# A graph layer in fp32 on one core: new planner constants, row pieces behind blocks, S and the last row in quarters

## The chip, the cores and the metric

The kernel runs on one core of a Trainium2 chip. The metric is the device time of one execution in microseconds; the kernel before takes 1051.52 us, the median of three runs (1050.91 to 1052.48). The profile shown was taken from one execution of 1051.63 us.

The engines are TensorE (PE; its weight loads are PEld), VectorE (DVE), ScalarE (ACT), GpSimd (POOL) and SyncE (SP), which here only issues transfers. Each runs its own instructions in order and waits on semaphores for the others.

## The reference, cut to what matters

```python
h = jnp.maximum(_layernorm(x, axis=-1), 0.0)          # x: (8192, 128)
A_hat = adj + jnp.eye(adj.shape[0])                   # adj: (8192, 8192), fp32
d_inv_sqrt = jnp.sum(A_hat, axis=1) ** (-0.5)
A_norm = d_inv_sqrt[:, None] * A_hat * d_inv_sqrt[None, :]
out = relu(A_norm @ (h @ W.T))                        # W: (128, 128)
return x + out
```

`adj` has 256 MB. A row's degree needs the whole row, and the matmul needs the degrees of its columns before it can use them. The kernel uses the symmetry of the scaling: with S = d * h (scaled rows of h), a result row is relu(d * ((A_hat @ S) @ W.T)) + x.

## The kernel before, in words

The 8192 rows are cut into 16 strips of 512 rows, and `adj` into 16 x 16 blocks of 512 x 512 (1 MB each). Block (i, j) is strip i, column j. S has 16 columns too, column j being 512 rows of h scaled by their degrees. A block (i, j) can be multiplied once it has landed, transposed, and column j of S is there; that is four matmuls of 128 x 512 outputs (line 679; each runs as two passes, so eight instructions), accumulated in one of seven PSUM banks over the blocks of strip i that come in a session.

A strip's row sums come from two sources. Blocks (i, 0) to (i, i+3) (the band, `BANDS`) are loaded transposed, once, and serve the row sums and the matmul: VectorE adds two halves (line 572), folds them (576) and adds them to the strip's sums (581, or 584 for the first one), TensorE adds over partitions with a vector of ones (the "mix", line 692). The rest of the strip, columns past the band, is loaded as whole rows ("far" pieces, line 460), which ScalarE sums (534) and VectorE folds into a far total (611, 615); these blocks are loaded again later, transposed ("again"). 178 blocks are loaded first, 78 far and 78 again, some 334 MB. On the diagonal block POOL adds the identity (481).

From sums to S: mix on TensorE, degree on VectorE (625), factor, scale and bias on POOL (511 to 518), and four operations on ScalarE that write S[g] (546), 128 rows each. TensorE waits for all four by one semaphore, `s_ready`.

All loads go through places of 1 MB ("slots", 18). SP issues them in order, each when its place is free: the former content summed and multiplied. Sessions that must give up their bank are parked in SBUF (540) or merged there (638). When a strip has all 16 blocks, its sum is gathered into `total` (649), multiplied with W.T (703), scaled and passed through relu (554), added to x (630) and stored (496).

The order of everything is written out by a planner (`Plan`), which runs through the kernel in steps of 0.1 us with constants for every cost: `US_MB` us a MB, `US_LAND` to landing, `US_BLOCK` a block, and so on. Each engine's instructions are emitted in the planner's order, so what it thinks of the rates decides which blocks stand ahead of a mix in TensorE's queue. Its choice of the next load is at lines 150 to 189: a block whose column of S is known, if fewer than `BACKLOG` such blocks are ahead and at least `LEAST` columns of it are known; else a far row piece of the present strip; and only when those are all issued, the band's blocks whose column is not known:

```python
if not (r and (g == G or ahead < BACKLOG[g])):
    if g < G and far_left[g]:
        r = far_left[g][0]
    elif g < G and [b for b in near_left[g] if ready[b] is None]:
        r = Load("first", g, [b for b in near_left[g] if ready[b] is None][0], 0, B)
```

Of the kernel before, what the change touches and what calls it, by code (L numbers as in the profile page):

```python
# [9 lines left out]
P = 128  # L10
SUB = 4
B = P * SUB
BANDS = (3,) * 16
SLOTS = 18
# [22 lines left out]
class Plan:  # L37


    def __init__(self, G):  # L40
# [33 lines left out]
        t, step = 8.0, 0.1  # L74
# [4 lines left out]
        dve_jobs += [(t, 0.4, "far", h) for h in range(G) if not far_left[h] and h < 2]  # L79

# [26 lines left out]
        def may(what, arg):  # L107
# [6 lines left out]
            if what == "scale":  # L114
                return normal_at.get(arg, 1e9) <= t
            return True

# [6 lines left out]
        while len(self.blocks) < G * G or dve_jobs or act_jobs or pe_jobs or pool_jobs or holder:  # L124
# [25 lines left out]
            if dma <= t and None in slot_busy:  # L150
                while g < G and not (near_left[g] or far_left[g]):
                    g += 1
                ahead = len(units) + sum(ready[self.loads[x[0]].column] is not None for x in waiting) + sum(
                    self.loads[n].block and ready[self.loads[n].column] is not None for _, n in flight)
# [5 lines left out]
                for k, (kind, i) in enumerate(choice):  # L160
                    left = again_left[i] if kind == "again" else near_left[i]
                    known = [b for b in left if ready[b] is not None]
                    if known and ((kind, i) == run or len(known) >= min(len(left), LEAST[g])):
                        r = Load(kind, i, known[0], 0, B)
# [6 lines left out]
                if r and r.block and ready[r.column] is None and slot_busy.count(None) < KEEP_FREE:  # L171
                    r = None
                if r:
                    left = {"far": far_left, "again": again_left, "first": near_left}[r.kind][r.strip]
                    left.remove(r if r.kind == "far" else r.column)
                    if r.block and ready[r.column] is not None:
# [23 lines left out]
            if dve <= t:  # L200
                job = pick(dve_jobs)
                if job:
# [3 lines left out]
                    if what == "add":  # L206
                        aux_free = dve + 0.3
                        put(dve + 1.0, "store", arg)
                    elif what == "degree":
                        aux_free = dve + 0.1  # L210
                        pool_jobs.append((dve + US_LAG, US_SCALE, "scale", arg))
# [22 lines left out]
            if act <= t:  # L234
                job = pick(act_jobs)
                if job:
# [24 lines left out]
            if pe <= t:  # L261
# [3 lines left out]
                if job:  # L265
# [4 lines left out]
                    if what == "mix":  # L270
                        dve_jobs.append((pe + US_LAG, US_DEGREE, "degree", arg))
# [454 lines left out]
```

## Time and profile before

| | before |
|---|---|
| time of three runs, us | 1051.52 (1050.91 to 1052.48) |
| time of the profiled execution, us | 1051.63 |
| its span, first to last instruction, us | 1049.8 |
| TensorE busy | 930.3 us (89%) |
| VectorE busy | 531.7 us (51%) |
| ScalarE busy | 210.8 us (20%) |
| POOL busy | 140.2 us (13%) |
| mean granted TensorE clock | 0.964 |
| moved by DMA | 363.37 MB (346 GB/s over the span) |

An engine's busy time is the time in which at least one of its instructions ran. The granted clock is a share of TensorE's full 2.4 GHz; 0.50 is the lower level, 1.2 GHz. A row of a sequence gives a start in us from the span's start, a duration, the engine, the line, the operation with its output and inputs, and in brackets how long the engine had been idle before it and what it had waited for. Runs of like instructions are merged into one row with a count. A MB is 1,048,576 bytes where a transfer is named, and 10^6 in rates.

### The profile page before, as it was taken

To read this page: it belongs to the slowest core of one execution; us is meant where nothing else is said; L and a number is where in the kernel's file an instruction comes from. 1 tells how busy PE (TensorE), PEld (TensorE's weight loads), DVE (VectorE), ACT (ScalarE), POOL (GpSimd) and SP (SyncE) were. 2 spreads that over 40 slices of the span, in tenths; PEclk is the share of its full clock that TensorE was granted. 3 is DMA by queue.
4 is the path that set the end of the run, shared out by engine and by line. 5 is a ranking of instruction groups with operands and counts; after the bars stand their busy time and mean duration, and the time that the engine had idled before them with its cause. 6 is when DMAs were issued, how large, how long until landed. Compare 5 with 4: busy or idle time off the path is not lost.

```text
span 1049.8 us, 7379 instructions
## 1 busy us (share of the span) xinstructions
PE 930.3 (89%) x2304; PEld 425.9 (41%) x2304; DVE 531.7 (51%) x806; ACT 210.8 (20%) x336; POOL 140.2 (13%) x201
## 2 busy tenths in 40 slices
PE   0016999849998899899999999999999999999997
PEld 0003444324443344444444444444444444444443
DVE  0325976359885697377783899878400100000001
ACT  6564013642123411311112100100000100000001
POOL 1111001120012101122010223430000100000001
PEclk9966999969999999899999999999999999999999
DMA  9999999999999999999898998888888998888301
GB/s 385 422 420 419 423 420 420 417 422 420 422 397 389 418 421 360 372 399 423 321 410 337 362 366 307 296 312 312 297 324 321 330 313 313 319 307 324 116 30 61
DMA packets 54598, 363.37 MB, mean 346 GB/s; under 512 B 6416, under 2 KB 6416, under 8 KB 16672
## 3 DMA queue, kind: packets, MB, share of 16 engines
q1 hardware_dynamic: 50688, 350.25, 85.1%
q0 software_dynamic: 3872, 12.65, 3.2%
q8 instruction: 19, 0.31, 0.1%
q14 instruction: 19, 0.16, 0.0%
HBM read 358.68 MB, written 4.19 MB: 346 GB/s over the span
## 4 chain that ended last, share of the span: by engine, by line
PE 65%; DMA 14%; issue 11%; DVE 4%; POOL 3%; SPq 2%; ACT 1%; ACTq 0%; POOLq 0%; DVEq 0%
PE acc L679 63%; DMA slot<-adj_t 8%; DMA slot<-adj 5%; DVE halves L572 2%; POOL slot L481 2%; PE aux L703 1%; DMA xg<-x 1%; DVE halves L576 1%; SPq L457 1%; SPq L460 1%; PE aux L692 1%; DVE parked L638 1%; POOL factor L511 1%; ACT S L546 0%; ACT slot L534 0%
## 5 line engine op out<-in xcount | busy, mean ns | idle before, releaser
L679 PE MATMUL acc<-slot,S 128*128 128x512 f32 x2048 | 905.7, 603 | 65.0 <-DMA slot<-adj_t 37.3
L679 PEld LDWEIGHTS acc<-slot,S 128*128 128x128 f32 x2048 | 393.5, 194 | 554.6 <-issue 535.0
L572 DVE TENSOR_TENSOR halves<-slot 128x1024 f32<-128x1024 f32 x178 | 219.0, 1230 | 59.4 <-DMA slot<-adj_t 58.9
L534 ACT ACTIVATE slot<-slot 128x1536 f32<-128x1536 f32 (+3 forms) x96 | 152.1, 1585 | 366.2 <-DMA slot<-adj 366.1
L649 DVE TENSOR_TENSOR total<-acc,parked 128x512 f32<-128x512 f32 x15 | 10.4, 692 | 212.6 <-PE acc L679 202.9
L581 DVE TENSOR_TENSOR S<-S,halves 128x512 f32<-128x512 f32 x162 | 114.9, 709 | 5.5
L576 DVE TENSOR_TENSOR halves<-halves 128x512 f32<-128x512 f32 x162 | 113.7, 702 | 5.5
L481 POOL TENSOR_TENSOR slot<-slot,ident 128x128 f32<-128x128 f32 x64 | 55.3, 892 | 256.0 <-DVE halves L572 256.0
L554 ACT ACTIVATE aux<-aux,factor 128x128 f32<-128x128 f32 x64 | 17.8, 341 | 271.3 <-PE aux L703 271.3
L546 ACT ACTIVATE S<-xg,bias,scale 128x128 f32<-128x128 f32 x64 | 26.3, 482 | 185.7 <-POOL bias L518 185.6
L692 PE MATMUL aux<-ones,S 128*128 128x1 f32 x128 | 16.1, 247 | 47.0 <-DVE S L581 47.0
L511 POOL TENSOR_TENSOR factor<-degree,minus_half 128x4 f32<-128x4 f32 x16 | 17.6, 1102 | 240.7 <-DVE degree L625 240.6
L611 DVE TENSOR_REDUCE far_total<-far_sums 128x4 f32<-128x12 f32 (+2 forms) x12 | 1.9, 159 | 79.0 <-ACT slot L534 79.0
L692 PEld LDWEIGHTS aux<-ones,S 128*128 128x128 f32 x128 | 17.5, 200 | 54.2 <-DVE S L581 47.0
L630 DVE TENSOR_TENSOR parked<-aux,parked 128x512 f32<-128x512 f32 x14 | 9.7, 692 | 54.2 <-ACT aux L554 54.2
L503 POOL TENSOR_TENSOR rstd<-variance,minus_half 128x4 f32<-128x4 f32 x16 | 22.9, 1433 | 104.9 <-DVE variance L603 104.9
L638 DVE TENSOR_TENSOR parked<-acc,parked 128x512 f32<-128x512 f32 x52 | 35.5, 684 | 0.2 <-PE acc L679 0.2
L492 POOL DMA_DIRECT2D parked<-x x14 | 7.6, 542 | 209.3 <-DVE total L649 209.3
L625 DVE TENSOR_TENSOR degree<-aux,far_total 128x4 f32<-128x4 f32 x16 | 2.6, 162 | 60.4 <-PE aux L692 60.3
L593 DVE BATCH_NORM_STATS2 stats<-xg 128x6 f32<-128x128 f32 x64 | 13.9, 278 | 31.9 <-DMA xg<-x 31.9
L703 PEld LDWEIGHTS aux<-w_t,total 128*128 128x128 f32 x128 | 16.7, 191 | 9.4 <-issue 9.4
L703 PE MATMUL aux<-w_t,total 128*128 128x128 f32 x128 | 16.9, 275 | 2.0 <-DVE parked L630 2.0
(30 smaller groups left out, 92.6 us busy)
## 6 DMA issues: line engine op xcount, KB each, us to landing
slot<-adj_t SPq DMA_DIRECT2D x256, 1024.0 KB, 8.3
slot<-adj SPq DMA_DIRECT2D x40, 1024.0 KB, 16.2
slot<-adj SPq DMA_DIRECT2D x44, 768.0 KB, 11.3
xg<-x POOLq DMA_DIRECT2D x17, 256.0 KB, 6.4
slot<-adj SPq DMA_DIRECT2D x8, 512.0 KB, 5.4
parked<-x POOLq DMA_DIRECT2D x14, 256.0 KB, 4.2
out<-parked POOLq DMA_DIRECT2D x14, 256.0 KB, 3.8
slot<-adj SPq DMA_DIRECT2D x4, 256.0 KB, 5.6
```

What stands on the lines that cost most here:

```text
L481: last = nc.gpsimd.tensor_tensor(out=own, in0=own, in1=ident[:], op=ALU.add)
L503: nc.gpsimd.tensor_tensor(out=rstd[:], in0=variance[:], in1=minus_half[:], op=ALU.pow).then_inc(rstd_ready, 1)
L511: nc.gpsimd.tensor_tensor(out=factor[:, g, :], in0=degree[:], in1=minus_half[:], op=ALU.pow).then_inc(factor_ready, 1)
L534: nc.scalar.activation(piece, piece, ACT.Copy, accum_out=far_sums[:, r.strip % 2, r.part, r.chunk:r.chunk + 1]).then_inc(far_summed, 1)
L546: last = nc.scalar.activation(S[:, g, s, :], xg[:, s, :], ACT.Relu, bias=bias[:, s:s + 1], scale=scale[:, s:s + 1])
L572: nc.vector.tensor_tensor(out=two[:], in0=slot[slots[n]][:, 0:2], in1=slot[slots[n]][:, 2:4], op=ALU.add).then_inc(halved, 1)
L576: nc.vector.tensor_tensor(out=two[:, 0], in0=two[:, 0], in1=two[:, 1], op=ALU.add).then_inc(folded, 1)
L581: nc.vector.tensor_tensor(out=row_sums(g), in0=row_sums(g), in1=two[:, 0], op=ALU.add).then_inc(row_added, 1)
L638: nc.vector.tensor_tensor(out=home, in0=acc[s["bank"]][:], in1=home, op=ALU.add).then_inc(merged_ready, 1)
L679: last = nc.tensor.matmul(acc[s["bank"]][:], S[:, r.column, t, :], slot[slots[n]][:, t], start=k == s["begin"] and t == 0, stop=k == s["en ...
L692: last = nc.tensor.matmul(aux[:, a:a + 1], row_sums(g)[:, a * P:(a + 1) * P], ones[:], start=True, stop=True)
L703: last = nc.tensor.matmul(aux[:, s * D:(s + 1) * D], total[:, s * P:(s + 1) * P], w_t[:], start=True, stop=True)
```

## The change

The planner's constants are new, and the time it starts from. `SLOTS` is 19, strip 0's band is five blocks wide instead of four. With `FAR_LAST` a strip's blocks with unknown columns are loaded ahead of its row pieces (unless the far part is empty). The planner's count of known blocks goes through `known`, which with `SOON = 0` is the same test as before. A column of S counts as ready 0.6 us after the start of its four operations; each of the four now signals, and TensorE waits ahead of each of a block's four matmuls for the quarter that it reads. The degree is planned when mix and far total are both there. One buffer of halves stays of two, and `total` lies in its second half. The last row's gather, projection, relu and add go by quarters through four PSUM banks, with a store from SP.

```diff
-BANDS = (3,) * 16
-SLOTS = 18
+BANDS = (4,) + (3,) * 15
+SLOTS = 19
+FAR_LAST = (1,) * 16
+SOON = 0
-US_MB = 2.8
-US_LAND = 2.2
+US_START, US_MB, US_LAND = 0.7, 2.52, 2.3
 US_BLOCK = 3.45
-US_FIRST, US_ADD, US_LAG = 2.1, 0.7, 0.2
-US_MIX, US_DEGREE, US_SCALE, US_HIDDEN, US_EYE = 1.0, 0.4, 1.7, 2.1, 2.1
+US_FIRST, US_ADD, US_LAG = 2.05, 0.75, 0.15
+US_MIX, US_DEGREE, US_SCALE, US_HIDDEN, US_EYE = 1.0, 0.3, 1.6, 1.8, 3.8
...
-        t, step = 8.0, 0.1
+        t, step = US_START, 0.1
...
+        def known(b):
+            return ready[b] is not None or SOON and not near_left[b] and not far_left[b]
...
-                    if g < G and far_left[g]:
+                    fresh = [b for b in near_left[g] if not known(b)] if g < G else []
+                    if g < G and far_left[g] and not (FAR_LAST[g] and fresh):
                         r = far_left[g][0]
-                    elif g < G and [b for b in near_left[g] if ready[b] is None]:
-                        r = Load("first", g, [b for b in near_left[g] if ready[b] is None][0], 0, B)
+                    elif fresh:
+                        r = Load("first", g, fresh[0], 0, B)
...
-                        ready[arg] = act + US_LAG
+                        ready[arg] = act - took + 0.6
...
-                        dve_jobs.append((pe + US_LAG, US_DEGREE, "degree", arg))
-                        if arg + 2 < G and not self.far_chunks[arg + 2]:
-                            dve_jobs.append((pe + 2 * US_LAG, 0.4, "far", arg + 2))
+                        mixed_at[arg] = pe + US_LAG
+                        if arg in far_at:
+                            dve_jobs.append((max(far_at[arg], mixed_at[arg]), US_DEGREE, "degree", arg))
...
-        halves = [sb(f"halves{k}", [P, 2, B]) for k in range(2)]
+        halves = sb("halves", [P, 2, B])
...
-        total = sb("total", [P, B])
+        total = halves[:, 1]
...
+        def projection(k, a):
+            return acc[final_banks[a]][:, 0:D] if k == G - 1 else aux[:, a * D:(a + 1) * D]
...
+            last_row = [e[1] for e in timeline if e[0] == "store"][-1]
+            sp.wait_ge(fin_ready, G)
+            sp.dma_start(out[last_row], x_out[G - 1]).then_inc(last_stored, 16)
...
                     for s in range(SUB):
-                        last = nc.scalar.activation(S[:, g, s, :], xg[:, s, :], ACT.Relu, bias=bias[:, s:s + 1],
-                                                    scale=scale[:, s:s + 1])
-                    last.then_inc(s_ready, 1)
+                        nc.scalar.activation(S[:, g, s, :], xg[:, s, :], ACT.Relu, bias=bias[:, s:s + 1],
+                                             scale=scale[:, s:s + 1]).then_inc(s_ready, 1)
...
-                    two = halves[rounds % 2]
-                    if halves_used[rounds % 2]:
-                        dve.wait_ge(row_added, halves_used[rounds % 2])
+                    if rounds:
+                        dve.wait_ge(row_added, rounds)
...
+                    if s["row"] in parked_rows and fins == G - 1:
+                        parked_there(dve, e[1])
+                        for a in range(SUB):
+                            at = slice(a * P, (a + 1) * P)
+                            nc.vector.tensor_tensor(out=total[:, at], in0=acc[s["bank"]][:, at],
+                                                    in1=parked[:, parked_rows.index(s["row"]), at],
+                                                    op=ALU.add).then_inc(total_ready if a == SUB - 1 else last_total, 1)
...
-                    pe.wait_ge(s_ready, r.column + 1)
                     there(pe, n)
                     if r.column == r.strip:
                         pe.wait_ge(eye_added, eye_no[n])
                     for t in range(SUB):
+                        pe.wait_ge(s_ready, SUB * r.column + t + 1)
                         last = nc.tensor.matmul(acc[s["bank"]][:], S[:, r.column, t, :], slot[slots[n]][:, t],
...
-                    pe.wait_ge(total_ready, fins + 1)
+                    in_parts = fins == G - 1 and e[1] in parked_rows
+                    if not in_parts:
+                        pe.wait_ge(total_ready, fins + 1)
                     if fins == 0:
                         pe.wait_ge(degree_ready, G)
                         pe.wait_ge(w_in, 16)
                     else:
                         pe.wait_ge(fin_ready, fins)
                     for s in range(SUB):
-                        last = nc.tensor.matmul(aux[:, s * D:(s + 1) * D], total[:, s * P:(s + 1) * P], w_t[:],
-                                                start=True, stop=True)
-                    last.then_inc(projected, 1)
+                        if in_parts and s < SUB - 1:
+                            pe.wait_ge(last_total, s + 1)
+                        elif in_parts:
+                            pe.wait_ge(total_ready, G)
+                        nc.tensor.matmul(projection(fins, s), total[:, s * P:(s + 1) * P], w_t[:],
+                                         start=True, stop=True).then_inc(projected, 1)
```

## Rows read from the trace of the kernel before

**Rows 1.** The page: engines; line groups with busy, mean ns, idle before.

```profile
PE 930.3 (89%) x2304; PEld 425.9 (41%) x2304; DVE 531.7 (51%) x806; ACT 210.8 (20%) x336; POOL 140.2 (13%) x201
...
L572 DVE TENSOR_TENSOR halves<-slot 128x1024 f32<-128x1024 f32 x178 | 219.0, 1230 | 59.4 <-DMA slot<-adj_t 58.9
...
L581 DVE TENSOR_TENSOR S<-S,halves 128x512 f32<-128x512 f32 x162 | 114.9, 709 | 5.5
```

**Rows 2.** TensorE's sequence, 0 to 620 us: start, us, what, idle before and releaser.

```profile
84.36 6.35 PE L679 MATMUL acc<-slot,S 128*128 128x512 f32 x8 [26.73 <-DMA slot<-adj_t]
...
94.95 98.89 PE L679 MATMUL acc<-slot,S 128*128 128x512 f32 x224 [3.46 <-ACT S L546]
...
224.38 6.31 PE L679 MATMUL acc<-slot,S 128*128 128x512 f32 x8 [10.59 <-DMA slot<-adj_t]
...
234.94 65.39 PE L679 MATMUL acc<-slot,S 128*128 128x512 f32 x146 [3.46 <-ACT S L546]
...
358.43 70.63 PE L679 MATMUL acc<-slot,S 128*128 128x512 f32 x160 [3.46 <-ACT S L546]
...
433.34 19.67 PE L679 MATMUL acc<-slot,S 128*128 128x512 f32 x40 [3.50 <-issue]
455.22 14.00 PE L679 MATMUL acc<-slot,S 128*128 128x512 f32 x32 [2.21 <-DVE parked L638]
```

**Rows 3.** Windows of 50 us: length, busy by engine, clock, DMA share, GB/s.

```profile
100.00:150.00 50.00, 50.00 (x118) 22.14 (x117) 43.01 (x57) 3.81 (x6) 2.46 (x2) 1.00 1.01 421
...
300.00:350.00 50.00, 46.08 (x110) 20.75 (x109) 34.27 (x53) 17.48 (x23) 11.25 (x14) 0.97 0.98 390
...
400.00:450.00 50.00, 46.50 (x110) 21.00 (x109) 26.39 (x44) 12.11 (x20) 7.51 (x11) 0.93 0.92 363
...
600.00:650.00 50.00, 49.29 (x121) 22.01 (x120) 46.35 (x77) 4.02 (x10) 16.28 (x20) 1.00 0.92 343
```

**Rows 4.** All engines' sequence in strip 1, 71 to 95 us.

```profile
71.82 1.91 ACT L534 ACTIVATE slot<-slot 128x2048 f32<-128x2048 f32 x1 [0.49 <-DMA slot<-adj]
...
74.05 0.17 DVE L615 TENSOR_SCALAR far_total<-far_total 128x4 f32<-128x4 f32 x1
...
91.53 0.16 DVE L625 TENSOR_TENSOR degree<-aux,far_total 128x4 f32<-128x4 f32 x1 [3.99 <-PE aux L692]
...
93.25 1.65 ACT L546 ACTIVATE S<-xg,bias,scale 128x128 f32<-128x128 f32 x4 [0.21 <-POOL bias L518]
```

**Rows 5.** The same view: last reduces of strips 5 and 6, and mix 6.

```profile
346.43 1.22 DVE L572 TENSOR_TENSOR halves<-slot 128x1024 f32<-128x1024 f32 x1
...
412.58 1.22 DVE L572 TENSOR_TENSOR halves<-slot 128x1024 f32<-128x1024 f32 x1
...
428.89 0.95 PE L692 MATMUL aux<-ones,S 128*128 128x1 f32 x8
```

**Rows 6.** Windows around the gap before 433.34 (clock is the third number from last).

```profile
433.34:438.00 4.66, 4.66 (x6) 2.08 (x7) 0.65 (x3) 3.87 (x6) 0.60 (x1) 0.51 1.01 425
```

**Rows 7.** Weight loads from 700 to 708 us, the first and last of 19.

```profile
700.07 0.19 PEld L679 LDWEIGHTS acc<-slot,S 128*128 128x128 f32 x1 [0.24 <-issue]
...
707.80 0.19 PEld L679 LDWEIGHTS acc<-slot,S 128*128 128x128 f32 x1 [0.24 <-issue]
```

**Rows 8.** All engines' sequence at the end, from the row before the last.

```profile
1040.07 1.05 PE L703 MATMUL aux<-w_t,total 128*128 128x128 f32 x8
...
1043.14 1.13 PE L703 MATMUL aux<-w_t,total 128*128 128x128 f32 x8 [2.02 <-DVE parked L630]
...
1044.31 1.11 ACT L554 ACTIVATE aux<-aux,factor 128x128 f32<-128x128 f32 x4 [2.04 <-PE aux L703]
...
1046.60 0.54 POOL L496 DMA_DIRECT2D out<-parked  x1 [2.75 <-DVE parked L630]
```

**Rows 9.** Transfers issued: count, KB each, median us to landing (the page).

```profile
slot<-adj SPq DMA_DIRECT2D x44, 768.0 KB, 11.3
```

More of the change, by code:

```diff
@@ L115, in may @@
                 return normal_at.get(arg, 1e9) <= t
-            return True
+            if what == "far":
+                return degrees >= arg - 1
+            return True
+        def known(b):
+            return ready[b] is not None or SOON and not near_left[b] and not far_left[b]
         def pick(jobs):
@@ L152, in __init__ @@
                     g += 1
-                ahead = len(units) + sum(ready[self.loads[x[0]].column] is not None for x in waiting) + sum(
-                    self.loads[n].block and ready[self.loads[n].column] is not None for _, n in flight)
+                ahead = len(units) + sum(known(self.loads[x[0]].column) for x in waiting) + sum(
+                    self.loads[n].block and known(self.loads[n].column) for _, n in flight)
                 r = None
@@ L175, in __init__ @@
                     left.remove(r if r.kind == "far" else r.column)
-                    if r.block and ready[r.column] is not None:
+                    if r.block and known(r.column):
                         run = (r.kind, r.strip)
@@ L208, in __init__ @@
                         put(dve + 1.0, "store", arg)
+                    elif what == "far":
+                        far_at[arg] = dve
+                        if arg in mixed_at:
+                            dve_jobs.append((max(dve, mixed_at[arg]), US_DEGREE, "degree", arg))
                     elif what == "degree":
                         aux_free = dve + 0.1
+                        degrees += 1
+                        if arg + 2 < G and not self.far_chunks[arg + 2]:
+                            dve_jobs.append((dve, 0.4, "far", arg + 2))
                         pool_jobs.append((dve + US_LAG, US_SCALE, "scale", arg))
@@ L372, in gcn_kernel @@
         stored = sem("stored")
+        last_stored = sem("last_stored")
         consts_ready = sem("consts_ready")
@@ L442, in parked_there @@
                 eng.wait_ge(merged_ready, merges.index(earlier[-1]) + 1)
+        final_banks = [b for b in range(NACC) if b != plan.sessions[gathers[-1]]["bank"]][:SUB]
+        def projection(k, a):
+            return acc[final_banks[a]][:, 0:D] if k == G - 1 else aux[:, a * D:(a + 1) * D]
         block = ctx.enter_context(nc.Block())
@@ L568, in _ @@
                     there(dve, n)
-                    two = halves[rounds % 2]
-                    if halves_used[rounds % 2]:
-                        dve.wait_ge(row_added, halves_used[rounds % 2])
-                    nc.vector.tensor_tensor(out=two[:], in0=slot[slots[n]][:, 0:2], in1=slot[slots[n]][:, 2:4],
+                    if rounds:
+                        dve.wait_ge(row_added, rounds)
+                    nc.vector.tensor_tensor(out=halves[:], in0=slot[slots[n]][:, 0:2], in1=slot[slots[n]][:, 2:4],
                                             op=ALU.add).then_inc(halved, 1)
@@ L575, in _ @@
                     if begun[g]:
-                        nc.vector.tensor_tensor(out=two[:, 0], in0=two[:, 0], in1=two[:, 1],
+                        nc.vector.tensor_tensor(out=halves[:, 0], in0=halves[:, 0], in1=halves[:, 1],
                                                 op=ALU.add).then_inc(folded, 1)
@@ L644, in _ @@
                     if fins >= 1:
-                        dve.wait_ge(projected, fins)
+                        dve.wait_ge(projected, SUB * fins)
                     dve.wait_ge(multiplied, s["end"] + 1)
-                    if s["row"] in parked_rows:
+                    if s["row"] in parked_rows and fins == G - 1:
                         parked_there(dve, e[1])
-                        nc.vector.tensor_tensor(out=total[:], in0=acc[s["bank"]][:],
+                        for a in range(SUB):
+                            at = slice(a * P, (a + 1) * P)
+                            nc.vector.tensor_tensor(out=total[:, at], in0=acc[s["bank"]][:, at],
+                                                    in1=parked[:, parked_rows.index(s["row"]), at],
+                                                    op=ALU.add).then_inc(total_ready if a == SUB - 1 else last_total, 1)
+                    elif s["row"] in parked_rows:
+                        parked_there(dve, e[1])
+                        nc.vector.tensor_tensor(out=total, in0=acc[s["bank"]][:],
                                                 in1=parked[:, parked_rows.index(s["row"]), :],
@@ L652, in _ @@
                     else:
-                        nc.vector.tensor_copy(total[:], acc[s["bank"]][:]).then_inc(total_ready, 1)
+                        nc.vector.tensor_copy(total, acc[s["bank"]][:]).then_inc(total_ready, 1)
                     fins += 1
```

52 lines of the change are left out of this document (29 added, 23 removed).

## The prediction

> **What bounds the kernel now.** I read the page's totals first, then TensorE's own sequence with its gaps, then the windows, and last the rows around a few gaps. TensorE is busy 930.3 of 1049.8 us [rows 1]; the other 119.5 us are the gaps of TensorE's sequence [rows 2] plus the two ends, so the sum can be made gap by gap. Two stretches differ. Up to 94.95 us TensorE runs two blocks and two mixes and otherwise waits for the first two columns of S. From 94.95 to 455 us there are seven gaps: 10.59, 2.21, and five from 3.46 to 3.92 of which three stand in the rows (the others are 3.50 before 198.13 and 3.92 before 324.78), 30.6 us in all; behind 455 less than 1 us is left until the tail. So whatever brings TensorE earlier to the last gap before 455 moves the end by as much: behind it comes matmul after matmul.
>
> Until about 360 us the transfers are the other limit: 421 GB/s and a share of 1.01 in 100:150, and the like in most 50 us windows up to there [rows 3], and each strip needs its 16 MB before its column of S exists. Where the block that ends TensorE's wait is the strip's last transfer (84.36 and 224.38 us, both "<-DMA slot<-adj_t" [rows 2]), the column is bound by bytes, and only the time from that landing to the first matmul with the new column can be shortened. It was 94.95 - 84.36 = 10.6 us for strip 1 and 234.94 - 224.38 = 10.6 for strip 3. For strip 5 the last reduce starts at 346.43 [rows 5] and the first matmul follows the gap that ends at 358.43: 12.0 us.
>
> In two other places the column is late by TensorE's order, not by bytes: strip 6's last reduce starts at 412.58, 2.6 us of vector work (1.23 and twice 0.71, the fold being like the add [rows 1]), but its mix comes at 428.89 [rows 5], behind matmuls, and then TensorE has nothing to do for the 3.50 us in which S is made. The code's planner puts a MB at 2.8 us; 421 GB/s make 2.49 us. It expected the strip later than it was, and put the mix behind all other work.
>
> **The change, step by step.**
>
> *Whole rows last.* Before, the last transfer of a strip is a block: it is halved, folded and added on VectorE, TensorE mixes (behind a block, in strip 1), then degree, factor, scale, bias, S. After, the blocks come first and a row piece comes last: reduces, mix and the identity's additions lie beside the row transfers. What stays behind the last landing is shown by strip 1's rows: sum on ScalarE from 71.82, far total finished at 74.05 + 0.17, together 2.4 us; degree at 91.53 to the first S operation at 93.25, 1.7 us [rows 4]. *S by quarters:* TensorE then waits for the first of four operations that take 1.65 us together, 0.4, and about 0.1 to see it: 0.5 us. Sum 4.6 us with no pauses, against 10.6: 6.0 us earlier for the columns 1 and 3. For column 5, 12.0 - 4.6 = 7.4; but there VectorE is busy with other blocks and works in order, so the far total can stand behind part of a reduce. One whole reduce (2.6) is the upper bound, nothing the lower; I take 0.4 and so 7.0 us. These don't add up: each strip is bound by bytes anew, so the shift at 358.43 contains those at 94.95 and 234.94 and the order gaps at 198.13 and 324.78 before it. What is late next in each strip is the row transfer itself, the 4.6 us chain and nothing longer.
>
> *Order replanned at 2.52 us a MB.* Behind 358 us the gap before 433.34 goes, since mix 6 can run some 13 us sooner, between blocks: 3.50 us. With it goes the slow start: the granted clock is 0.51 from 433.34 to 438.00 [rows 6], the lower of the two levels (1.2 instead of 2.4 GHz), after 3.5 us without a matmul; 4.66 x 0.49 = 2.3 us. The wait of 2.21 us for a merge at 455.22 is a matter of VectorE's queue: between 0 and 2.2, I take 1.1. Lower end of the replan: nothing, if another gap opens there; upper end, the transfers' own pauses come in too: 390 instead of 421 GB/s in 300:350 [rows 3] is 50 x 0.074 = 3.7 us.
>
> *19 places, one strip-0 block more.* The wider band saves one reload of 1 MB: 2.5 us where transfers bind, nothing where they have pauses (share 0.92 in 400:450 [rows 3]); reloads come mostly late, so 0. It costs one reduce of 2.6 us on VectorE in strip 0, beside row transfers. The added place by itself: between 0 and the 3.7 us above; 0 taken.
>
> *One buffer of halves instead of two.* Each reduce now waits for the one before. An add that waits for the fold on its own engine sits idle 5.5 us in 162 times [rows 1], 0.03 us; some overlap of writes is lost too, and I bound the whole at three times that, 0.1, or 18 us on VectorE in 179 reduces, on no path while it has time. In its full window 600:650, 46.35 of 50 us [rows 3], there are at most 46.35 / 2.6 = 17 reduces; 1.7 us more still fit: 0. If that cover were gone, up to the 1.7 would fall on TensorE through merges, as the 2.21 us did.
>
> *Waits on S for each quarter.* 256 blocks get 3 more waits on TensorE, 768, nearly always on something long there; behind each stands the matmul stream. A block's border carries such waits already. From 700.07 to 707.80 there are 18 steps of weight loads, two borders at least among them (a block has eight), and the mean is 7.73 / 18 = 0.429 us [rows 7]; all 17 rows between stand 0.42 to 0.43 apart. So 0; the last digit bounds it at 768 x 0.01 = 7.7 us. A wait and its cost are also priced by the Trainium skill: "Advanced Engine Details and Errata", Network/Comms, gives 50 to 100 ns for a sequencer's reading of a semaphore. Were that added to TensorE's path, an estimate from that page would be 768 x 0.05 to 0.1 = 38 to 77 us, and the kernel slower; this trace doesn't agree with it for waits already met, as a border costs nothing.
>
> *Last row in quarters.* From 1040.07 (project of the row before) the span lasts another 9.7 us [rows 8]. The project of the last row still waits for the add of the row before, so its start at 1043.14 stays if the two last rows still end together. Behind it project 1.13, relu 1.11 and an add of about 0.7 overlap by quarters: about 0.8 + 0.5 less. The store goes out on SP instead of POOL, whose issue took 0.54; 0 to 1 less, I take 0.6. 1.9 in all; if the new order ends with one row alone, the 3.07 us from 1040.07 to 1043.14 shrink too, to the gather. Range 1 to 4.4; I take 2.5.
>
> **Sum.** 7.0 + 3.5 + 2.3 + 1.1 + 2.5 = 16.4 us. The profiled execution took 1051.63 us (span 1049.8 and 1.8 around it), 0.1 from the median of 1051.52. 1051.6 - 16.4 = 1035.2: I predict 1035 us.
>
> **Rivals.**
>
> *More than that.* Upper ends together: 7.4 + 3.7 + 5.8 + 2.2 + 0.7 (the gap before 603.97) + 4.4 = 24.2, so 1027; less only if the 10.59 us gap before 224.38 is filled as well. Against it: in that stretch all columns that exist have been multiplied, and strip 3's bytes set the time. 1022 to 1028.
>
> *The latency is given back on VectorE.* The far total, the degree and the merges stand in one queue with reduces that now wait for one another. If the far total comes behind a reduce and a merge (2.6 + 0.7) each time and a stall for a late row holds the merges that free TensorE's banks, the chain is 7.9 us instead of 4.6: 10.6 - 7.9 = 2.7 at the last strip bound by bytes, plus 2.5 of the tail: 1046. For it: 46.35 us of VectorE in 50 in 600:650, and the wait at 455.22. Against: up to 360 us VectorE has pauses. It covers 1042 to 1049.4.
>
> *Slower: places run out.* Blocks that are loaded before their column exists hold their places through the whole strip. At the row transfers of strip 2 these are (0,2) (0,3) (0,4) (1,2) (1,3) (1,4) (2,2) to (2,5), 10 of 19; with 5 of backlog and one in the matmul 3 places are left for row pieces, where it was 7 of 18 before. A piece of 768 KB takes 11.3 us from issue to landing [rows 9] and 1.5 of summing: 3 x 0.75 MB in 12.8 us is 0.18 MB/us, and beside blocks at one in 3.43 us (0.29 MB/us) 0.11 is needed to fill 0.40. So it should do. If not, the transfers pause as in 300:350, 390 instead of 421 GB/s, now over the 350 us that are bound by them: 350 x 0.074 = 26 us, 1051.6 - 16.4 + 26 = 1061. It decides from 16.4 / 350 = 4.7% on, below about 401 GB/s.
>
> *It doesn't do what it says:* the new order has other gaps of the same sum, as TensorE's queue is fixed and the rates are only near the real ones. 1050 to 1053.
>
> **How the numbers follow.** Forecast (1028 to 1042) 0.60, more 0.08, given back (1042 to 1049.4) 0.18, nothing 0.05, places 0.09. A measurement of this kernel tells about 0.2%, 2.1 us, from no change: faster 0.86, same 0.05, slower 0.09. The range goes from 1024, three us beyond the sum of the upper ends, to 1050, where the given-back case has ended; it leaves out the places and the far ends.
>
> **What would show it.** Right: the first matmul after strip 1 near 89 us, after strip 3 near 229, after strip 5 near 351; the last landing of these strips a row piece on ScalarE; no gap of 3.5 us near 430 and no slow clock behind it; 420 GB/s up to 350 us; 256 blocks at 3.43 us; a tail of some 7 us behind the last block. Wrong: a windowed rate below 401 GB/s before 350 us with SP waiting for matmuls (places); a degree that stands over 2 us behind the ScalarE sum (VectorE's queue); steps over 0.43 us inside blocks (waits); or columns 1, 3 and 5 as late as before.

## The result: 3.8 us faster, where 16.4 were forecast

The changed kernel takes 1048.07 us (median of nine runs, 1047.06 to 1050.55), the kernel before 1051.89 beside it: a ratio of 0.9966, 95% interval 0.9956 to 0.9977. The profiled execution took 1049.57 us. The forecast was 1035. The direction was right and the time lies inside the range, but three quarters of the forecast gain did not come. 

The page of the changed kernel, in the columns of [rows 1] (the row of numbers is the bandwidth in 40 equal slices of the span):

```profile
span 1047.7 us, 7203 instructions
...
PE 930.5 (89%) x2304; PEld 424.9 (41%) x2304; DVE 534.0 (51%) x801; ACT 211.4 (20%) x336; POOL 145.9 (14%) x200
...
GB/s 383 420 419 421 423 419 420 418 420 421 406 422 414 419 420 419 392 421 409 402 348 316 315 298 308 306 307 316 305 309 345 301 317 319 311 312 316 106 29 62
...
L597 DVE TENSOR_TENSOR halves<-slot 128x1024 f32<-128x1024 f32 x179 | 221.0, 1235 | 88.9 <-DMA slot<-adj_t 79.1
...
L605 DVE TENSOR_TENSOR S<-S,halves 128x512 f32<-128x512 f32 x163 | 115.8, 711 | 5.6
```

TensorE is busy 930.5 us, where [rows 1] has 930.3, and idle 1047.7 - 930.5 = 117.2 instead of 119.5. The forecast's 16.4 us were 14.1 of idle time and 2.3 of slow clock; measured are 2.3 and about nothing. Now TensorE's sequence, to be laid beside [rows 2] (start, us, what, idle before and its releaser; L716 is the block matmul, L729 the mix, L746 the project):

```profile
90.89 50.79 PE L716 MATMUL acc<-slot,S 128*128 128x512 f32 x112 [29.49 <-ACT S L575]
...
229.02 32.83 PE L716 MATMUL acc<-slot,S 128*128 128x512 f32 x72 [15.14 <-ACT S L575]
...
325.76 6.50 PE L716 MATMUL acc<-slot,S 128*128 128x512 f32 x8 [4.65 <-DVE parked L668]
...
347.72 24.27 PE L716 MATMUL acc<-slot,S 128*128 128x512 f32 x56 [0.83 <-ACT S L575]
...
426.92 1.05 PE L729 MATMUL aux<-ones,S 128*128 128x1 f32 x8 [1.70 <-DVE S L605]
...
433.18 3.70 PE L716 MATMUL acc<-slot,S 128*128 128x512 f32 x8 [1.67 <-DVE parked L668]
...
438.83 34.60 PE L716 MATMUL acc<-slot,S 128*128 128x512 f32 x80 [1.95 <-DVE parked L668]
...
528.91 1.46 PE L729 MATMUL aux<-ones,S 128*128 128x1 f32 x8 [2.01 <-DVE S L605]
530.23 30.68 PE L716 MATMUL acc<-slot,S 128*128 128x512 f32 x64
563.13 1.53 PE L729 MATMUL aux<-ones,S 128*128 128x1 f32 x8 [2.21 <-DVE S L605]
564.51 34.04 PE L716 MATMUL acc<-slot,S 128*128 128x512 f32 x72
...
1043.26 1.16 PE L746 MATMUL acc<-w_t,halves 128*128 128x128 f32 x8 [2.00 <-DVE parked L654]
```

What was forecast up to column 5 is there: it starts at 347.72 instead of 358.43, with one block fewer done by then (3.4 us), so 7.3 us of real lead. Following the ends of the blocks in both sequences, the 115th of 256 blocks ends at 526.9 us, 9.3 us ahead of the kernel before. The 127th ends at 581.4 us, 3.1 us *behind* it. The last block ends at 1040.37 and 1040.23 us, so before the tail nothing is left. The whole lead is lost in 55 us, and there the rows show two gaps that the kernel before does not have: at 528.91 and at 563.13 a mix waits some 2 us for VectorE's add. That is more than 4.2 us, as the windows show (columns as in [rows 3], clock third from last):

```profile
400.00:450.00 50.00, 44.69 (x109) 19.51 (x108) 37.45 (x60) 15.66 (x26) 8.28 (x14) 1.00 0.99 404
450.00:500.00 50.00, 50.00 (x123) 22.47 (x122) 38.89 (x66) 13.54 (x17) 14.15 (x16) 1.00 0.99 405
500.00:550.00 50.00, 47.99 (x116) 22.01 (x115) 38.45 (x66) 10.31 (x20) 14.53 (x18) 0.93 0.96 383
550.00:600.00 50.00, 47.79 (x116) 22.07 (x115) 43.00 (x67) 4.36 (x12) 12.10 (x15) 0.93 0.85 313
...
530.00:532.00 2.00, 2.00 (x4) 1.05 (x5) 0.33 (x2) 0.33 (x2) 0.00 (x0) 0.50 0.95 270
...
534.00:536.00 2.00, 2.00 (x3) 0.80 (x3) 1.43 (x2) 0.00 (x0) 0.00 (x0) 0.50 0.99 410
```

Behind each gap the granted clock is 0.50, that is 1.2 GHz, for some 6 us: 3 us lost. Wait 2.0 to 2.2, slow mix 0.5 (1.46 and 1.53 against 0.95), slow clock 3: about 5.6 us for each, 11 for both. The changed kernel also runs one mix more in this stretch (0.95), which makes nearly all of the 12.4 us lost between the 115th block and the 127th. From 100 to 500 us the transfers move 404 to 420 GB/s in every 50 us window; the kernel before fell to 363 in 400:450 [rows 3]. In 550:600 they drop to 313 GB/s, where the kernel before moved 351.

What makes VectorE late? These are the last reduces ahead of the two mixes (start, us, what, idle before):

```profile
526.18 1.23 DVE L597 TENSOR_TENSOR halves<-slot 128x1024 f32<-128x1024 f32 x1
...
560.39 1.22 DVE L597 TENSOR_TENSOR halves<-slot 128x1024 f32<-128x1024 f32 x1 [3.76 <-DMA slot<-adj_t]
```

Ahead of the second VectorE stood idle for 3.76 us, until the block landed. Ahead of the first it had no pause: the block had landed at 523.19, and VectorE came to it 3.0 us later, from other reduces. So one mix waits for data, the other for VectorE's queue, whose own blocks may have come late. Two explanations stand. *Mixes planned a little early* (theory A): these two instructions alone stand too early in TensorE's fixed queue, and later ones would keep the lead. *The pace* (theory B): the planner counts 2.52 us for a MB. By 500 us 194.2 MB had landed (counted from the landings), 2.57 us each, as x is loaded by the same engines and the queue has pauses. Then the data drop behind the order more and more; moving one consumer moves the gap to the next. The planner's code, run by itself, tells when it expects each landing. Against that, the last blocks of the strips 7, 8, 10 and 11 landed 4.3, 6.2, 8.4 and 13.4 us late (the last at 560.37 instead of 547.0), as theory B says.

### The profile page after: what moved, and what is told of

Read it like the earlier page. It is cut to its first block, busy times and chain, and to the rows that moved or that the text cites. A ratio compares the mean times of both kernels' runs of the same rounds, so it can differ in the third digit from the quotient of the medians.

```text
span 1047.7 us, 7203 instructions
## 1 busy us (share of the span) xinstructions
PE 930.5 (89%) x2304; PEld 424.9 (41%) x2304; DVE 534.0 (51%) x801; ACT 211.4 (20%) x336; POOL 145.9 (14%) x200
## 4 chain that ended last, share of the span: by engine, by line
PE 71%; DMA 10%; issue 7%; DVE 6%; SPq 2%; POOL 2%; ACT 1%; DVEq 0%; POOLq 0%; ACTq 0%
PE acc L716 69%; DMA slot<-adj_t 6%; DMA slot<-adj 3%; DVE halves L597 3%; DVE halves L601 1%; SPq L482 1%; PE aux L746 1%; DVE S L605 1%; PE aux L729 1%; SPq L479 1%; DMA xg<-x 1%; ACT slot L563 1%; POOL factor L540 0%; POOL rstd L532 0%; POOL slot L509 0%
## 5 line engine op out<-in xcount | busy, mean ns | idle before, releaser
L716 PE MATMUL acc<-slot,S 128*128 128x512 f32 x2048 | 904.3, 602 | 83.7 <-ACT S L575 72.5
L716 PEld LDWEIGHTS acc<-slot,S 128*128 128x128 f32 x2048 | 392.4, 193 | 572.9 <-issue 549.1
L686 DVE TENSOR_TENSOR halves<-acc,parked 128x512 f32<-128x512 f32 x14 | 9.7, 692 | 242.9 <-PE acc L716 236.8
L540 POOL TENSOR_TENSOR factor<-degree,minus_half 128x4 f32<-128x4 f32 x16 | 22.4, 1402 | 425.0 <-DVE degree L648 425.0
L509 POOL TENSOR_TENSOR slot<-slot,ident 128x128 f32<-128x128 f32 x64 | 52.9, 855 | 42.3 <-DVE halves L597 41.9
L729 PE MATMUL aux<-ones,S 128*128 128x1 f32 x128 | 17.5, 258 | 28.2 <-DVE S L605 28.2
L532 POOL TENSOR_TENSOR rstd<-variance,minus_half 128x4 f32<-128x4 f32 x16 | 25.6, 1597 | 99.9 <-DVE variance L626 99.9
L729 PEld LDWEIGHTS aux<-ones,S 128*128 128x128 f32 x128 | 18.0, 209 | 37.1 <-DVE S L605 32.2
L668 DVE TENSOR_TENSOR parked<-acc,parked 128x512 f32<-128x512 f32 x38 | 25.9, 683 | 0.0
L746 PEld LDWEIGHTS aux<-w_t,halves 128*128 128x128 f32 x120 | 15.8, 192 | 7.2 <-issue 7.2
L563 ACT ACTIVATION_READ_ACCUMULATOR slot<-slot 128x1 f32 x96 | 17.9, 186 | 0.0
L746 PE MATMUL aux<-w_t,halves 128*128 128x128 f32 x120 | 15.8, 275 | 0.0
L525 POOL DMA_DIRECT2D out<-parked x13 | 7.0, 541 | 60.3 <-DVE parked L654 60.3
```

The lines of the kernel that those rows point to most:

```text
L509: last = nc.gpsimd.tensor_tensor(out=own, in0=own, in1=ident[:], op=ALU.add)
L532: nc.gpsimd.tensor_tensor(out=rstd[:], in0=variance[:], in1=minus_half[:], op=ALU.pow).then_inc(rstd_ready, 1)
L540: nc.gpsimd.tensor_tensor(out=factor[:, g, :], in0=degree[:], in1=minus_half[:], op=ALU.pow).then_inc(factor_ready, 1)
L563: nc.scalar.activation(piece, piece, ACT.Copy, accum_out=far_sums[:, r.strip % 2, r.part, r.chunk:r.chunk + 1]).then_inc(far_summed, 1)
L668: nc.vector.tensor_tensor(out=home, in0=acc[s["bank"]][:], in1=home, op=ALU.add).then_inc(merged_ready, 1)
L716: last = nc.tensor.matmul(acc[s["bank"]][:], S[:, r.column, t, :], slot[slots[n]][:, t], start=k == s["begin"] and t == 0, stop=k == s["en ...
```

## The experiments

**Two mixes later.** Mixes 10 and 11, with what hangs on them, are put 7 us later in the order:

```
+        late = set()
+        for i in (10, 11):
+            late |= {(k, i) for k in ("mix", "degree", "scale", "hidden")} | {(k, i + 1) for k in ("x", "normalise", "spread")}
...
+        events = [(at + (7.0 if what in late else 0.0), k, what) for at, k, what in events]
```

> The order of the changed kernel, but mix 10 and mix 11 stand two blocks later in TensorE's queue (with their degrees, scales and S behind them; their columns are first used five blocks later). Theory A, the planner put these two mixes ahead of reduces that land late, and TensorE pays the wait and the half clock behind it: in the changed kernel the two gaps are 2.01 and 2.21 us, the mixes take 0.5 more each, and 6.9 us and 6.0 us run at a clock of 0.50, 3.4 and 3.0 lost; together 11.6 us. Expected 1036 to 1039 us, no gap of 2 us before a mix between 500 and 600. Theory B, the transfers bind there and TensorE only waits at another place: 1045 to 1049, with a new gap before a block.

Measured: 1048.77 us, ratio 0.9962 (0.9948 to 0.9976), the same as the change. TensorE's sequence of this kernel (L723 block, L736 mix):

```profile
547.34 17.40 PE L723 MATMUL acc<-slot,S 128*128 128x512 f32 x40 [2.48 <-ACT S L582]
...
593.70 1.45 PE L736 MATMUL aux<-ones,S 128*128 128x1 f32 x8 [4.04 <-DVE S L612]
```

The gaps ahead of mixes 10 and 11 are gone. In their place column 10 is waited for (2.48), and mix 12 waits 4.04. Both hang in part on what the edit itself put later: the degree of strip 10 was formed at 544.95, 10.5 us behind its mix, and strip 12's last block, landed at 584.55, was reduced at 590.98, behind other reduces and a pause of 1.66 us for the moved x. So this way of moving the two mixes gains nothing, and it alone does not decide between A and B.

**Fewer bytes, in both kernels.** The row pieces of strips 6 to 11 are transferred and summed at half width (10.5 MB less; half of their columns are left out of the degrees). The order is untouched. The same edit goes into the changed kernel and into the one before (the sum's line is cut likewise):

```
-                        sp.dma_start(to[:, 0:r.columns], adj_rows[r.strip, r.part][:, first:first + r.columns]).then_inc(
+                        width = r.columns // (2 if r.strip >= 6 else 1)
+                        sp.dma_start(to[:, 0:width], adj_rows[r.strip, r.part][:, first:first + width]).then_inc(
...
```

> The changed kernel, but the row pieces of the strips 6 to 11 are loaded and summed at half their width (half of these columns are left out of the sums; 10.5 MB less by 550 us, 26 us of transfer), order and places as they are. Theory B1, bytes: after column 5 TensorE is ahead of what has landed, and the mixes 7, 10 and 11 wait for transfers in the end; with fewer bytes these waits and the slow clocks behind them go, 8 to 14 us faster than the changed kernel: 1034 to 1040. Theory B2, places: loads go out only as TensorE frees places, so fewer bytes help little: 1044 to 1048.

> The kernel before with the same row pieces at half width. Its gaps behind 360 us (3.50 before 433, 2.21 before 455) come from its order and from a merge, not from landings, so in both theories 1049 to 1052. If it falls by 8 us or more as well, bytes bind it in places that I did not see, too.

Measured: changed kernel 1034.51 us, ratio 0.9832 (0.9817 to 0.9847), 13.6 us below the change as it is; kernel before 1053.88, ratio 1.0019 (1.0009 to 1.0028), no gain. TensorE in the thinned changed kernel (L717 block, L730 mix), and its window:

```profile
522.04 0.95 PE L730 MATMUL aux<-ones,S 128*128 128x1 f32 x8
522.85 27.71 PE L717 MATMUL acc<-slot,S 128*128 128x512 f32 x64
550.40 0.95 PE L730 MATMUL aux<-ones,S 128*128 128x1 f32 x8
551.21 31.15 PE L717 MATMUL acc<-slot,S 128*128 128x512 f32 x72
```

```profile
500.00:550.00 50.00, 50.00 (x124) 22.58 (x123) 43.44 (x73) 8.00 (x24) 14.76 (x20) 1.00 0.89 348
```

No mix waits there, TensorE is busy 50.00 of 50, and the time is the forecast's. The last blocks of the strips 7, 8, 10 and 11 land up to 0.8 us ahead of the plan instead of 4.3 to 13.4 behind it. VectorE's queue alone is not the cause: it came to strip 10's last block 3.5 us after the landing (514.67 and 518.21; in the changed kernel it was 3.0), and the mix did not wait. So the lead is real, and it is lost because blocks land late, behind the order, from 360 us on. (A half piece also frees its place and ScalarE sooner; the pair does not part this from the bytes.) In the kernel before the same bytes bought nothing: its gaps up to 455 stayed, behind them TensorE had next to no wait to lose, and the transfers only moved less (283 GB/s in 400:450 instead of 363). The change made TensorE, in this order, faster than its data, and with that the transfers the limit of a stretch where they had not been one.

**The planner's pace.** Two kernels: the change with all the planner's old rates (2.8 us a MB among them), and with rates as the changed kernel's own trace has them. Neither changes the bytes, the places or the bands:

```
-US_START, US_MB, US_LAND = 0.7, 2.52, 2.3
+US_START, US_MB, US_LAND = 8.0, 2.8, 2.2
...
```

> The changed kernel with the planner's old constants (start 8.0, 2.8 us a MB and the rest); whole rows last, 19 places, quarters stay. Theory A, the earlier columns come from whole rows last and survive, but mixes stand behind other blocks again and gaps of 3.5 us before new columns come back: 1046 to 1051, with no wait of a mix for VectorE. Theory E, the new constants alone make the gain and whole rows last nothing: 1051 to 1056.

```
-US_START, US_MB, US_LAND = 0.7, 2.52, 2.3
-US_BLOCK = 3.45
+US_START, US_MB, US_LAND = 0.7, 2.57, 2.3
+US_BLOCK = 3.435
...
-                            pe_jobs.append((dve + 0.8, 1.6, "project", s["row"]))
+                            pe_jobs.append((dve + 0.1, 0.95, "project", s["row"]))
```

> The changed kernel with the planner at 2.57 us a MB (what the changed kernel's landings up to 500 us show, reloads of x and pauses included), 3.435 us a block and 0.95 us a projection; all else the same, so the same bytes. Theory B1 (transfers bind up to some 570 us, and an order can't get round it): the two gaps before mixes 10 and 11 may go, another comes; 1043 to 1049. Theory A (the mixes' place alone): 1035 to 1040.

Measured: old rates 1047.39 us, ratio 0.9949 (0.9935 to 0.9964); 2.57 us a MB 1041.68, ratio 0.9895 (0.9868 to 0.9922). The first: replanning at 2.52 gained nothing over the old rates, what the change won had other parts as its source. With the old rates TensorE loses its time earlier (42.46 of 50 us busy in 300:350, 45.23 in 350:400), and between 450 and 700 no mix waits. The second fell between the two ranges: the order at the real pace is worth 6.4 us and not all of it. Three rates were changed in it and not run one by one. An estimate from their differences puts the MB first: 194 x 0.05 = 9.7 us by 500 us, against 115 x 0.015 = 1.7 for the blocks; the projections come later. TensorE's sequence at 2.57:

```profile
351.29 32.87 PE L716 MATMUL acc<-slot,S 128*128 128x512 f32 x72 [3.85 <-ACT S L575]
...
457.58 22.57 PE L716 MATMUL acc<-slot,S 128*128 128x512 f32 x48 [2.58 <-DVE parked L668]
...
522.07 0.95 PE L729 MATMUL aux<-ones,S 128*128 128x1 f32 x8
...
594.23 1.05 PE L729 MATMUL aux<-ones,S 128*128 128x1 f32 x8 [1.54 <-DVE S L605]
```

The gap near 528 is gone (the mix at 522.07 waits for nothing), others stand before 457.58 (2.58) and 594.23 (1.54). The last blocks of the strips 10 and 11 still land 2.8 and 4.3 us behind its plan. My statement that the bytes alone decide, whatever the order, fell with it.

**Backlog and bands.** Blocks loaded ahead of their column hold places that row pieces want. Two whole plans at 2.57 us a MB differ from the change in bands, backlog (4 instead of 5), two smaller settings and a mix planned later; the second one's are:

```
-BANDS = (4,) + (3,) * 15
+BANDS = (5, 3, 3, 2, 3, 3, 3, 3, 3, 3, 3, 2, 3, 3, 3, 3)
-BACKLOG = (5,) * 16
+BACKLOG = (4,) * 16
...
-LEAST = (2,) * 17
-FAR_LAST = (1,) * 16
+LEAST = (2, 2, 2, 2, 2, 2, 2, 3, 2, 2, 2, 2, 2, 2, 2, 2, 2)
+FAR_LAST = (1, 1, 1, 1, 1, 1, 1, 1, 1, 1, 1, 1, 1, 0, 1, 1)
...
```

> As the run at 2.57, and with five further choices of the planner: strip 0's band of six blocks, bands of 2 in the strips 8 and 11 and of 4 in 14, 4 instead of 5 known blocks ahead, three known columns wanted in strip 7 and one in the strips 10 and 14, row pieces first in strip 13, mixes planned 2 us later. One fewer block ahead leaves a place more for row pieces. Theory B2 (places and bytes together): transfers pause less, 1036 to 1044. If only the bytes count, which are 1 MB more than in the changed kernel: 1045 to 1050.

> A second such plan: strip 0's band of six, bands of 2 in the strips 3 and 11, 4 known blocks ahead, three known columns wanted in strip 7, row pieces first in strip 13, mixes 0.5 us later. Same expectations as for the first: 1036 to 1044 by places and bytes together, 1045 to 1050 by bytes alone.

Measured: 1031.58 us, ratio 0.9802 (0.9784 to 0.9821), and 1029.93, ratio 0.9792 (0.9772 to 0.9812); both are faster than either range. Three more kernels take plan b apart: plan b at the change's three rates again (and without the 0.5 us by which it plans its mixes later); the change at 2.57 with only the backlog lowered to 4; the change at 2.57 with only bands and the small settings.

> Best plan so far (1029.9: bands, backlog of 4, pace 2.57) planned again with the change's own rates (2.52 us a MB, 3.45 a block, 1.6 a projection). Theory A, the planned pace is what loses the lead: the mixes stand ahead of the data again, gaps of some 2 us near 500 to 600, 1041 to 1049. Theory B, the plan's shape (bands, backlog) is what wins: the order stands the wrong pace, 1029 to 1035.

> The plan at 2.57 us a MB (1041.7) with a backlog of 4 blocks instead of 5, the bands as in the change. If the place that is left for row pieces makes the last 12 us: 1029 to 1034. If the bands do: 1039 to 1044, as at a backlog of 5.

> The plan at 2.57 us a MB (1041.7) with the bands of the best plan (5, 3, 3, 2, ..., one MB more to transfer) and the backlog of 5 left. If the bands make the last 12 us: 1029 to 1034. If the backlog does: 1039 to 1044.

Measured: plan b at 2.52 1044.69, ratio 0.9925 (0.9902 to 0.9948); backlog 4 alone 1029.78, ratio 0.9788 (0.9768 to 0.9808); bands alone 1035.85, ratio 0.9847 (0.9824 to 0.9871). So the planned rates cost 14.8 us in the best plan (1044.69 - 1029.93), and the backlog 11.9 in the plan at 2.57 (1041.68 - 1029.78). With a backlog of 4 the bands add nothing, with one of 5 they give 5.8, which lies between the two ranges. Page, windows and TensorE's sequence of the change with pace 2.57 and backlog 4, the same 333 MB and 19 places as the change:

```profile
span 1027.2 us, 7213 instructions
...
PE 921.3 (90%) x2304; PEld 422.9 (41%) x2304; DVE 538.5 (52%) x806; ACT 211.0 (21%) x336; POOL 145.5 (14%) x200
```

```profile
500.00:550.00 50.00, 50.00 (x124) 22.60 (x123) 44.87 (x70) 12.56 (x20) 12.80 (x16) 1.00 0.97 397
550.00:600.00 50.00, 50.00 (x130) 23.21 (x129) 45.01 (x66) 6.02 (x16) 14.30 (x18) 1.00 0.96 392
```

```profile
347.21 25.97 PE L716 MATMUL acc<-slot,S 128*128 128x512 f32 x56 [3.85 <-ACT S L575]
...
516.87 0.95 PE L729 MATMUL aux<-ones,S 128*128 128x1 f32 x8
517.68 34.58 PE L716 MATMUL acc<-slot,S 128*128 128x512 f32 x80
552.09 0.95 PE L729 MATMUL aux<-ones,S 128*128 128x1 f32 x8
552.90 34.58 PE L716 MATMUL acc<-slot,S 128*128 128x512 f32 x80
```

Column 5 starts where it does in the change (347.21 against 347.72), and from there TensorE runs on: idle 1027.2 - 921.3 = 105.9 us instead of 117.2, and busy 921.3 instead of 930.5, mostly as the granted clock stays at 1.00 from 352 us to 1000. The transfers move 397 and 392 GB/s where the change moved 383 and 313, and the plan at 2.57 with a backlog of 5 moved 377 and 366. That plan's transfers also pause early: 407 GB/s in 150:200 and 398 in 250:300, where a backlog of 4 has 419 and 421. By 350 us 136 MB had landed with 4 and 134 with 5, and column 5 starts at 347.21 instead of 351.29. The last blocks of the strips 7, 8, 10 and 11 land 2.7 to 4.0 us ahead of its plan. This is the fastest kernel here, with plan b beside it: 18.3 us ahead of the change, 22 ahead of the kernel before.

Plan b at 2.52 shows the lack again, in TensorE's sequence:

```profile
500.05 5.40 PE L716 MATMUL acc<-slot,S 128*128 128x512 f32 x8 [3.41 <-DVE parked L668]
506.91 10.57 PE L716 MATMUL acc<-slot,S 128*128 128x512 f32 x24 [1.46 <-DVE parked L668]
...
543.39 1.05 PE L729 MATMUL aux<-ones,S 128*128 128x1 f32 x8 [0.99 <-DVE S L605]
```

**The parts of the change.** Whole rows first again, in a plan made anew:

```
-FAR_LAST = (1,) * 16
+FAR_LAST = (0,) * 16
```

> The changed kernel with row pieces ahead of the blocks of unknown columns again, as before; the planner makes a new order with it. Theory A, whole rows last bring the columns 1, 3 and 5 forward by some 6 to 7 us: these columns come near 95, 235 and 357 us again, and the time is 1050 to 1058. Theory C, the blocks in a row at a strip's head are what makes VectorE late, and the change would have gained without them: 1037 to 1044.

Measured: 1051.53 us, ratio 1.0001 (0.9992 to 1.0010). The columns 1 and 3 come at 94.00 and 233.75 again. Without this part nothing of the change's gain is left.

One wait for all of S in place of four, the order untouched:

```
+                    pe.wait_ge(s_ready, SUB * (r.column + 1))
                     for t in range(SUB):
-                        pe.wait_ge(s_ready, SUB * r.column + t + 1)
```

> The changed kernel in its own order, but TensorE waits once in a block, for all four quarters of S. Theory A: column 1 and column 3 come 1.2 us later (three operations of ScalarE), gaps that transfers bind don't add up, so 1.0 to 2.0 us slower, 1049 to 1050. Theory D, 768 more waits cost TensorE something: faster than the changed kernel by 1 to 8 us.

Measured: 1052.23 us, ratio 1.0000 (0.9992 to 1.0009), some 4 us above the change and above the range: the quarters are worth more than the 1.2 us that they take off one column (column 5 starts at 349.85, 2.1 us later). Taking away either part alone, whole rows last or the quarters, takes the whole gain, so the parts do not add up. What their 768 waits cost is read from ten blocks in a row, in the kernel before:

```profile
564.35 34.58 PE L679 MATMUL acc<-slot,S 128*128 128x512 f32 x80
```

The changed kernel takes 34.60 us for ten (at 438.83), with 30 waits more: 0.02 us.

18 places in place of 19, with a new plan (the far total is also planned only behind the one before it):

```
-SLOTS = 19
+SLOTS = 18
...
```

> The changed kernel with 18 places, order replanned for them (and a far total is planned only behind the one before it, which changes nothing with 19). Theory B2, places: from 500 us on 16 to 18 of 19 places hold blocks, so one fewer costs some 3.4 us, a block, or more: 1051 to 1055. Theory B1, bytes: the place is worth nothing, 1046 to 1050.

Measured: 1065.04 us, ratio 1.0118 (1.0105 to 1.0132), 17 us above the change and 10 above the worse of the two ranges. Its window, and TensorE's waits (total us, times, longest):

```profile
300.00:350.00 50.00, 43.70 (x96) 18.85 (x96) 31.68 (x50) 19.71 (x24) 6.58 (x10) 0.90 0.98 382
```

```profile
PE acc L716 <- DVE parked L668: 16.7, 9, 5.3
```

With a place fewer the transfers pause (382 GB/s, where the change moves 418) in a stretch that bytes bind, and TensorE waits for merges. Whether 20 places would gain was not run.

One buffer of halves instead of two, in the kernel before:

```
-        halves = [sb(f"halves{k}", [P, 2, B]) for k in range(2)]
+        halves = [sb("halves0", [P, 2, B])]
...
-                    two = halves[rounds % 2]
+                    two = halves[0]
...
```

> The kernel before with one buffer of halves instead of two, order unchanged. As predicted, 0: 1050.5 to 1053. Theory F, each reduce that waits for the one before delays merges and mixes: 3 us or more slower, 1055 and above, with more waits of TensorE for VectorE.

Measured: 1052.25 us, ratio 0.9994 (0.9984 to 1.0003). It costs nothing there, but reduces in a row start 2.78 us apart (582.09 and 584.87 in its trace) and not 2.59 (583.55 and 586.14 in the kernel before), 0.19 more for each. The changed kernel with two buffers was not run.

## Why the prediction was wrong, by its own steps

The step that failed stands in its first part: "whatever brings TensorE earlier to the last gap before 455 moves the end by as much: behind it comes matmul after matmul". That was true of TensorE at its old times. It says nothing of the data that TensorE would find if it came 9 us earlier. I had put the transfers' limit at "Until about 360 us", from windows of a kernel that was slow enough for them: [rows 3] has 363 GB/s in 400:450, and I read spare bandwidth where there was an order that asked for less. The thinned pair shows it: 13.6 us from fewer bytes with the change, nothing before it.

Term by term:

- *Whole rows last and S by quarters, 7.0 us up to column 5*: confirmed. 90.89 (forecast 89), 229.02 (229) and 347.72 (351) with one block fewer done, 7.3 us of lead. Strip 1's was 4.1 instead of 6.0. From the landing of the last row piece (85.08, 224.41, 341.47) to the first matmul it was 5.8, 4.6 and 6.2 us, where 4.6 was summed. One row was misread: strip 5's last reduce starts at 349.01, not 346.43, and its block had landed at 345.72, so the 12.0 us were 12.7 from the landing.
- *The replan, 5.8 us for the gap at 433.34 and its slow clock*: the gap of 3.50 [rows 2] and the low clock behind it [rows 6] did go. I named the lower end ("nothing, if another gap opens there") and did not go below it. But gaps of 1.70, 1.67 and 1.95 us opened between 425 and 439, and those at 528.91 and 563.13 with their low clock, about 11 us together. This is the mis-sized term: at 2.52 the replan is worth nothing beside the old rates (1048.07 against 1047.39).
- *The merge's wait, 1.1*: moved, not gone (1.67 and 1.95 before 433.18 and 438.83).
- *The tail, 2.5*: right. From the start of the last project to the end it was 1049.8 - 1043.14 = 6.7 us [rows 8] and is 1047.7 - 1043.26 = 4.4, so 2.2 less. It is most of what is left in the end.
- *19 places, 0 taken*: too small. The place is worth 17 us in the changed kernel. The slower rival had the right mechanism, at one place fewer.
- *One buffer of halves, 0*: confirmed in the kernel before. But a reduce takes 0.19 us more, where I bounded it at 0.1, and in the changed kernel it stands in the path once: six steps in a row between 504.72 and 526.18 make, as an estimate, 1.1 of the 3.0 us by which VectorE was behind ahead of mix 10.
- *Waits for the quarters, 0*: confirmed by the ten blocks in 34.60 and 34.58 us. The Trainium skill's price of 50 to 100 ns for reading a semaphore ("Advanced Engine Details and Errata", Network/Comms), which as an estimate would have made 38 to 77 us here, does not show in the path of TensorE: 30 waits more cost 0.02 us there.

Of the rivals, "given back on VectorE" has the time (1046) but not the cause. VectorE's adds are what the mixes wait for. Ahead of mix 11 VectorE itself waits for a landing (3.76 us); ahead of mix 10 its queue was 3.0 us behind, as that rival has it. But the queue was 3.5 us behind in the thinned kernel too, without a wait, and with VectorE busy for 45 us in 50 the kernel at pace 2.57 and backlog 4 has no gap there.

What stays open: that a backlog of 4 helps by leaving places to row pieces is argued from the transfers that no longer pause; how many places are free at each time was not counted. The three planner rates were not parted, and one buffer against two was not tried in the changed kernel. The gap sums are of single executions. And the 4 us of the quarters were followed only to column 5.

## What to carry to other kernels

A lead of one engine is worth only what the next resource can follow: before a gain is carried to the end, ask what the freed engine meets if it comes earlier, and whether a low bandwidth there is a spare or an order that asks for less. A planner's rate belongs to the landings over the whole stretch, with the side traffic and the pauses in it (2.57 us a MB here), not to the best windows (421 GB/s, 2.49); where queues are fixed, rates up to 2% too fast cost 6 to 15 us. A cheap test for it is to take bytes away without touching the order, in both kernels.

## What the runs showed of the hardware

Two gaps of nearly one length had different prices, in two views of the changed kernel's windows:

```profile
432.00:436.00 4.00, 2.82 (x7) 1.39 (x8) 1.63 (x3) 1.85 (x4) 0.00 (x0) 1.00 1.01 420
436.00:440.00 4.00, 2.05 (x6) 0.73 (x5) 2.70 (x4) 2.50 (x3) 0.00 (x0) 1.00 1.03 425
...
564.00:568.00 4.00, 4.00 (x8) 2.00 (x8) 3.83 (x7) 0.48 (x2) 1.92 (x4) 0.50 1.01 426
568.00:572.00 4.00, 4.00 (x8) 1.77 (x7) 3.79 (x5) 1.16 (x4) 3.99 (x5) 0.71 0.60 248
```

The gaps of 1.67 and 1.95 us, each between two blocks, left the granted clock at 1.00. The gap of 2.21 us with a mix behind it (eight matmuls of one column, 1.53 us) was followed by 0.50 (1.2 GHz) up to 568 and 0.71 in the next 4 us, as at 530 to 536 after the gap of 2.01. These two waits ahead of mixes so cost more than twice their own length. Other rows keep this from being a rule: the gap of 1.70 ahead of the mix at 426.92 left the clock at 1.00, a gap of 2.50 ahead of a block (207.70) was followed by 0.57 in 208 to 212, and one of 2.48 ahead of a block in the kernel with two mixes later (547.34) by 1.00. Which of the two, the gap's length or the mix, decides was not separated.
